# GNN layer 0 on one core: how pair, attribute and permuting items are ordered on PE, where the low one-hots are made, and where the slot tables are built

## What was changed

In the step list, the items of a step are spread by a phase number and sorted, so that pair, attr, perm and rank items alternate; before, a step held its pairs first, then its attrs, then ranks and perms. Pairs may begin at step 8 (before 12), at 1.45 a step; attrs begin at step 17 (before 14), at 1.15 and then 1.6 a step (before 0.6, 1.05, 1.9). The slot tables are built in steps 11 to 15 (before 0 to 5). DVE adds the sum of an item at the start of the item that follows it, whatever its kind; before, the sum of pair q was added within pair q+1 and that of attr j within attr j+1. The one-hot of a pair is made two pairs ahead (before one). Every fourth group of parts 2 to 4 has its low one-hot made on DVE (before none), every third of part 1 and every second of part 0 as before. The attribute one-hots have four buffers (before three). `ps_v` and `ps_c` are now two halves of `ps_w`, and once the permuting is over the attribute sums alternate between `ps_w` and `ps_a`. `ps_g` remains the one window of nearly all pairs.

```diff
@@ by_vector
-        return p == 0 and i % 2 == 0 or p == 1 and i % 3 == 2
+        return i % (2, 3, 4, 4, 4)[p] == 0
@@ steps
-        prep = {0: "tiles", 1: "upto", 2: "pick", 4: "nodes", 5: "slots", 6: "numbers"}
+        prep = {11: "tiles", 12: "upto", 13: "pick", 14: "nodes", 15: "slots", 86: "edges", 87: "firsts", 89: "ends 0",
+                91: "ends 1", 93: "flags", 95: "split"}
...
-            if j >= 12:
-                for _ in range(2):
-                    if pairs <= self.Q and (pairs == self.Q or self.last_gather(pairs) + 2 <= j):
-                        put(j, "pair", pairs)
-                        pairs += 1
-                due += 0.6 if 14 <= j <= 28 else 1.05 if j < 75 else 1.9
-                while due >= 1 and attr < NB + 1:
-                    put(j, "attr", attr)
-                    attr, due = attr + 1, due - 1
+            def put(kind, tasks, phase):
+                items.extend(((k + phase) / len(tasks), kind) + t for k, t in enumerate(tasks))
+
+            pairs_due += 1.45 if j >= 8 else 0.0
+            some = []
+            while pairs_due >= 1 and len(some) < 2 and pairs <= self.Q and (
+                    pairs == self.Q or self.last_gather(pairs) + 2 <= j):
+                some.append((pairs,))
+                pairs, pairs_due = pairs + 1, pairs_due - 1
+            pairs_due = min(pairs_due, 2.0)
+            put("pair", some, 0.1)
+            attr_due += 0.0 if j < 17 else 1.15 if j < 75 else 1.6
...
+            put("attr", some, 0.5)
...
+                put("rank", [(p, k) for k in spread(n + 3, rank_at[p], rank_to[p], j)], 0.7)
...
+                put("perm", [(p, k - 2) for k in spread(groups + 2, perm_at[p], perm_to[p], j)], 0.3)
...
+            plan.append([tuple(t[1:]) for t in sorted(items, key=lambda t: t[0])])
@@ layer0
-    AB, OB, LB = 4, 3, 3
+    AB, OB, LB = 4, 4, 3
...
-        ps_t, ps_v, ps_p, ps_c = psum("ps_t", [P, BANK]), psum("ps_v", [P, BANK]), psum("ps_p", [P, BANK]), psum(
-            "ps_c", [P, BANK])
+        ps_t, ps_p = psum("ps_t", [P, BANK]), psum("ps_p", [P, BANK])
+        ps_w = psum("ps_w", [P, U, BANK // 2])
+        ps_v, ps_c = (ps_w[:, 2 * h:2 * h + 2, :].rearrange("p a w -> p (a w)") for h in range(2))
...
+        order = [task for tasks in steps for task in tasks]
+        late = min(k[1] for k in order[order.index(("loc", NP - 1)):] if k[0] == "attr") + 1
+
+        def attr_bank(j):
+
+            return ps_w if j > late and (j - late) % 2 else ps_a
@@ vector
+            def add_last(task, k):
+
+                if task == "pair" and k < Q:
...
+                    add_src(k, bases2.pop(k))
+                elif task == "attr" and k < NB:
...
+                    add_attr(k, bases.pop(k))
+
+            last = (None, 0)
             for tasks in steps:
                 for task, *which in tasks:
+                    add_last(*last)
+                    last = (task, which[0]) if task in ("pair", "attr") else (None, 0)
                     if task == "pair":
                         q = which[0]
-                        for k in ((0, 1) if q == 0 else (q + 1,)):
+                        for k in ((0, 1, 2) if q == 0 else (q + 2,)):
                             if k < Q:
                                 make_onehot_s(k)
-                        if q:
...
-                            add_src(q - 1, bases2[q - 1])
-                    elif task == "attr":
-                        j = which[0]
-                        if j:
...
-                            add_attr(j - 1, bases[j - 1])
@@ tensor, sum_attr
-                pe.wait_ge(attr_added, j + 1)
-                clear_window(pe, m, ps_a, P + 1)
+                pe.wait_ge(attr_added, j + 1 if j <= late else j)
+                if j == late + 1:
+                    pe.wait_ge(decoded, NP)
+                    pe.wait_ge(chunk_placed, plan.chunk0[NP])
+                bank = attr_bank(j)
+                clear_window(pe, m, bank, P + 1)
```

More of the change, by code:

```diff
@@ L228, in steps @@
         NP = self.NP
-        plan = [[] for _ in range(200)]
-        def put(step, *task):
-            plan[step].append(task)
-        prep = {0: "tiles", 1: "upto", 2: "pick", 4: "nodes", 5: "slots", 6: "numbers"}
-        rank_at = (None, 0, 10, 30, 52)
-        perm_at = (None, 2, 14, 34, 56)
-        perm_to = (None, 9, 28, 51, 74)
-        pairs, attr, due = 0, 0, 0.0
-        for j in range(len(plan)):
-            if j >= 12:
-                for _ in range(2):
-                    if pairs <= self.Q and (pairs == self.Q or self.last_gather(pairs) + 2 <= j):
-                        put(j, "pair", pairs)
-                        pairs += 1
-                due += 0.6 if 14 <= j <= 28 else 1.05 if j < 75 else 1.9
-                while due >= 1 and attr < NB + 1:
-                    put(j, "attr", attr)
-                    attr, due = attr + 1, due - 1
+        plan = []
@@ new lines, in steps @@
+        prep = {11: "tiles", 12: "upto", 13: "pick", 14: "nodes", 15: "slots", 86: "edges", 87: "firsts", 89: "ends 0",
+                91: "ends 1", 93: "flags", 95: "split"}
+        once = {(0, 0): ("count", 0), (1, 0): ("turn", 0), (2, 0): ("loc", 0)}
+        rank_at = (None, 0, 11, 31, 54)
+        rank_to = (None, 1, 14, 34, 57)
+        perm_at = (None, 2, 15, 35, 58)
+        perm_to = (None, 9, 28, 51, 74)
+        for p in range(1, NP):
+            once[max(perm_at[p], 4), p] = ("count", p)
+            once[perm_to[p] + 1, p] = ("turn", p)
+            once[perm_to[p] + 2, p] = ("loc", p)
@@ new lines, in spread @@
+        def spread(count, first, last, j):
+            n = last - first + 1
+            return [k for k in range(count) if first + k * n // count == j]
+        pairs, attr, pairs_due, attr_due, j = 0, 0, 0.0, 0.0, 0
+        while pairs <= self.Q or attr <= NB:
+            items = []
+            def put(kind, tasks, phase):
[9 more added lines that the diff above has]
+            attr_due += 0.0 if j < 17 else 1.15 if j < 75 else 1.6
+            some = []
+            while attr_due >= 1 and attr <= NB:
+                some.append((attr,))
+                attr, attr_due = attr + 1, attr_due - 1
+            put("attr", some, 0.5)
@@ L249, in steps @@
             for p in range(1, NP):
                 n = len(self.chunks[p])
[L251 to L261, removed]
@@ L262, in steps @@
-                if j == perm_to[p]:
[L263 to L269, removed]
-            if j in prep:
[L271 to L280, removed]
+                put("rank", [(p, k) for k in spread(n + 3, rank_at[p], rank_to[p], j)], 0.7)
+                if j == rank_to[p]:
+                    items += [(1.0, "place", p), (1.1, "first", p)]
+                groups = self.group0[p + 1] - self.group0[p]
@@ new lines, in steps @@
+                put("perm", [(p, k - 2) for k in spread(groups + 2, perm_at[p], perm_to[p], j)], 0.3)
+                if j == perm_to[p]:
+                    items.append((1.2, "decode", p))
+                if (j, p) in once:
+                    items.append((0.9,) + once[j, p])
+            if (j, 0) in once:
+                items.append((0.95,) + once[j, 0])
+            if j in prep:
+                items.append((0.45, prep[j]))
+            plan.append([tuple(t[1:]) for t in sorted(items, key=lambda t: t[0])])
@@ L281, in steps @@
+            j += 1
         return plan
@@ L324, in layer0 @@
         pick = sb("pick", [CR, CC, K])
-        upto = m.src_sum[:].rearrange("p n w -> p (n w)")[0:CR, 0:CC * K].rearrange("r (c k) -> r c k", c=CC)
+        upto = m.attr_sum[:].rearrange("p n w -> p (n w)")[0:CR, 0:CC * K].rearrange("r (c k) -> r c k", c=CC)
         spare = m.x1[:].rearrange("p n d -> p (n d)")
@@ L510, in _ @@
             act.wait_ge(preset, PRESET + AB)
-            fill(m.attr_sum[:], (g.NT + U - 1) * (P + 1)).then_inc(attr_added, 1)
+            fill(m.src_sum[:], (g.NT + U - 1) * (P + 1)).then_inc(src_added, 1)
             for n in range(plan.group0[1]):
@@ L530, in _ @@
                         act.wait_ge(picks_ready, CC)
-                        fill(m.src_sum[:], (g.NT + U - 1) * (P + 1)).then_inc(src_added, 1)
+                        fill(m.attr_sum[:], (g.NT + U - 1) * (P + 1)).then_inc(attr_added, 1)
                     elif task == "turn":
@@ L712, in add_attr @@
                 dve.wait_ge(attr_added, j + 1)
-                dve.tensor_tensor(acc, acc, ps_a[:, :, 0:P + 1], ALU.add).then_inc(attr_added, 1)
+                dve.tensor_tensor(acc, acc, attr_bank(j)[:, :, 0:P + 1], ALU.add).then_inc(attr_added, 1)
             def add_src(q, base_no):
@@ L762, in _ @@
             bases, bases2 = {}, {}
+            def add_last(task, k):
+                if task == "pair" and k < Q:
+                    p, at = plan.part_of_pairs(k)
+                    if at % 10 == 0:
+                        found = numbers(nc, dve, m.base2_i, k, min(10, plan.K2[p] // U - at), NT - 1)
```

(41 more changed lines are left out.)

## What the kernel has to compute

```python
def _L0_gnn_ref(x, edge_index, W, b):
    row, col = (edge_index[0], edge_index[1])
    n = x.shape[0]
    agg = jax.ops.segment_sum(x[col], row, num_segments=n)
    deg = jax.ops.segment_sum(jnp.ones((row.shape[0],), dtype=x.dtype), row, num_segments=n)
    agg = agg / (deg[:, None] + 1e-06)
    h = jnp.concatenate([x, agg], axis=1)
    return jax.nn.relu(h @ W + b)
...
    # in layer 1
    loop_sum = jax.ops.segment_sum(edge_attr, dst, num_segments=n)
    cnt = jax.ops.segment_sum(jnp.ones((src.shape[0],), x.dtype), dst, num_segments=n)
...
edge_index = jnp.stack([src, dst])
x = _layernorm(x + _L0_gnn_ref(x, edge_index, L0_gnn_W, L0_gnn_b), axis=-1)
x = _layernorm(x + _L1_gnn_ref(x, edge_index, edge_attr_128, L1_gnn_W_l, ...), axis=-1)
```

## Where the time went without the edit

| | |
|---|---|
| time, median of 3 (us) | 1579.27 (1578.56 to 1580.57) |
| profiled execution, its time (us) | 1578.68 |
| its span (us) | 1576.9 |
| busy: PE / PE weight load | 1181.5 us (75%) / 1031.9 us (65%) |
| busy: DVE / ACT / POOL | 1030.9 (65%) / 946.2 (60%) / 901.9 us (57%) |
| granted TensorE clock, mean | 0.895 |

### One profiled run, no edit

The page is one execution under the profiler, slowest core; times in us unless marked ns, Lnnn a source line. Parts: engine busy times, 40 slices in busy tenths (PEclk is TensorE's granted clock), DMA queues, the critical chain, the costliest instruction groups (busy, mean ns, idle before and its releaser), DMA issues. The chain is left out here.

```text
span 1576.9 us, 30126 instructions
## 1 busy us (share of the span) xinstructions
PE 1181.5 (75%) x8100; PEld 1031.9 (65%) x8113; DVE 1030.9 (65%) x2073; ACT 946.2 (60%) x2641; POOL 901.9 (57%) x896
## 2 busy tenths in 40 slices
PE   7587677677766777676669878887878888888860
PEld 6285566556654776566556678787778777777750
DVE  5644444555445553545556568898898888888866
ACT  5174477437974698645514586566666666666515
POOL 0845374575637564755100576777777777777504
PEclk9999688869887897998999989999999999998975
DMA  2120121222312232434311233333333333333101
GB/s 60 41 60 28 39 72 52 66 71 80 99 55 79 68 101 76 131 109 113 89 33 42 59 111 91 95 100 100 96 102 99 102 95 100 100 103 95 43 0 41
DMA packets 154727, 122.13 MB, mean 77 GB/s; under 512 B 19931, under 2 KB 139960, under 8 KB 154568
## 3 DMA queue, kind: packets, MB, share of 16 engines
q1 hardware_dynamic: 126888, 63.47, 14.0%
q0 software_dynamic: 27680, 56.74, 13.1%
HBM read 116.90 MB, written 3.24 MB: 76 GB/s over the span
## 5 line engine op out<-in xcount | busy, mean ns | idle before, releaser
L469 POOL DMA_INDIRECT gathered<-in_x,row_idx x416 | 422.6, 1016 | 333.4 <-issue 118.3
L1402 POOL DMA_INDIRECT xl<-xl_rows,src_idx x429 | 437.7, 1020 | 142.9 <-issue 128.9
L503 ACT ACTIVATE low<-apart_l,value,minus_value 125x128 f32<-125x128 f32 x373 | 153.9, 482 | 59.2 <-PE ps_v L906 56.6
L1680 PE MATMUL ps_cs<-w_e,attr_t 128*125 128x128 f32 x904 | 184.8, 288 | 0.0
L1681 PE MATMUL ps_cs<-src_sum,onehot_ct 128*125 x904 | 184.5, 288 | 0.0
L985 PE MATMUL ps_g<-gathered,onehot_s 128*128 x1056 | 181.1, 327 | 0.0
L985 PEld LDWEIGHTS ps_g<-gathered,onehot_s 128*128 128x128 f32 x1056 | 166.8, 239 | 6.9 <-issue 0.6
L496 ACT ACTIVATE apart_l<-column,low_f 125x128 f32<-125x128 f32 x373 | 118.8, 388 | 73.3 <-DVEq L634 67.4
L906 PE MATMUL ps_v<-high,low 125*128 125x96 f32 (+2 forms) x850 | 140.2, 333 | 27.9 <-ACT low L503 25.9
L906 PEld LDWEIGHTS ps_v<-high,low 125*128 125x128 f32 x850 | 134.8, 247 | 31.8 <-ACT low L503 28.6
L485 ACT ACTIVATE onehot<-apart 125x512 f32<-125x512 f32 x113 | 71.2, 630 | 136.4 <-PE ps_a L969 134.5
(11 more groups left out here) (316 smaller groups left out, 2310.0 us busy)
## 6 DMA issues: line engine op xcount, KB each, us to landing
attr<-in_ea SPq DMA_DIRECT2D x452, 62.5 KB
attr_c<-in_ea SPq DMA_DIRECT2D x452, 62.5 KB
xl<-xl_rows,src_idx POOLq DMA_INDIRECT x449, 3.0
gathered<-in_x,row_idx POOLq DMA_INDIRECT x416, 2.8
xl_rows<-x_nodes SPq DMA_DIRECT2D x5, 320.0 KB, 2.5
out<-x SPq DMA_DIRECT2D x4, 320.0 KB
out<-x SPq DMA_DIRECT2D x1, 256.0 KB
src_i<-in_src SPq DMA_DIRECT2D x1, 207.5 KB
```

The source lines that it names most:

```text
L469: pool.indirect_dma_start(out=rows[:, k % (RING_G * U), 0:P], out_offset=None, in_=a["x"], in_offset=bass.IndirectOffsetOnAxis(ap=row_idx[ ...
L503: act.activation(low[n % LB][:, u, :], apart_l[:, u, :], ACT.Relu, bias=value[:, t:t + 1], scale=minus_value[:, t:t + 1]).then_inc(low_rea ...
L1402: pool.indirect_dma_start(out=xl[off % RING][:, u, :], out_offset=None, in_=m.xl_rows, in_offset=bass.IndirectOffsetOnAxis(ap=m.src_idx[:, ...
L1680: pe.matmul(out, attr_t[off % 2][:, u, :], m.w_e[:], start=True, stop=False)
```

## Forecast, written ahead of the run

The prediction took a loop between PE and DVE, more than any full engine, to set layer 0. Its terms, 50 + 20 + 10 + 15 - 28 = 67 us, took 1579 to 1512 us, range 1465 to 1560 us.

## On the chip

Faster: a run takes 6.1% less time than it did.

| | before | after |
|---|---|---|
| median (us) | 1578.91 | 1483.25 (1479.44 to 1485.71) |
| ratio | 1 | 0.9391, 95% interval 0.9369 to 0.9414 |
| span of the profiled execution (us) | 1576.9 | 1480.8 |
| layer 0 ends at (us, the reciprocal of `degree`) | 820.0 | 721.5 |
| the rest of the span (us) | 756.9 | 759.3 |

All of the gain lies in layer 0: 820.0 - 721.5 = 98.5 us. The lead grows all along. The five `decode` items came at 38.3, 132.0, 293.3, 456.7 and 615.7 us before and at 38.1, 114.0, 265.7, 415.7 and 561.8 us after. That makes leads of 18, 28, 41 and 54 us at the last four, and 98.5 us at the end. So 54 us were won up to the last `decode`, while parts were still ranked and permuted, and 45 us in the tail after it (204.3 us before, 159.7 us after), in which pairs and attrs are left.

What follows compares the result with a forecast made beforehand.

Steps and rivals of the forecast that it cites:

- first term: Layer 0: ready work put between back-to-back pairs removes 50 of PE's 97.8 us of waiting for the addition to src_sum.
- Attribute waits: Layer 0: 20 of PE's 26.9 us of waits for ps_a go, since the late ones alternate banks.
- Low one-hots, 10 us to go: Dense permuting in layer 0: 10 of PE's 21.1 us of waits go, as a quarter of ACT's groups move to DVE.
- Clock, 15 us to come back: Layer 0: PE gets more even work, so some granted clock comes back, an estimated 15 us.
- The charge of 28 us: Layer 0: about 20 more low one-hot groups on DVE, its stops for PE's sums, and slot tables amid early pairs.
- The forecast of the other side: Layer 0: DVE, waiting for PE's sum of each item, falls into lockstep with PE; 1600 us; chance of slower 0.09.

## Review

### Why the prediction was right

Point by point. "Late adding" is that of the kernel before, the sum of pair q within pair q+1; "prompt adding" is that of the change, each sum at the start of the next item. "The changed kernel" is the one after. "Low one-hots on ACT" means those of parts 2 to 4.

- **The main cause of the measured outcome is the alternation of the items.** Spreading pair, perm, attr and rank items within each step was put alone into the kernel before and took the time from 1580.54 to 1489.86 us (ratio 0.9409, 0.9358 to 0.946); the whole change had 0.9391. Taken out of the variant that has neither the low one-hots on DVE nor the prompt adding, it turned 1503.55 into 1595.99 us, slower than before. With the alternation alone, PE's wait for the addition to src_sum, which frees the window of the pairs, fell from 113.8 to 46.5 us (60 to 840 us). The prediction named this as its first term, work between two pairs, and said the loop between PE and DVE bound the layer. Both held.
- **The other edits partly cancel.** Step by step: the alternation alone 1489.86 us; with earlier pairs, the new pace, later tables and new buffers and banks 1503.55 us; with a quarter of the low one-hots on DVE as well 1467.28 us; with prompt adding as well, which is the changed kernel, 1483.25 us.
- **The wait of PE for the addition to src_sum was 97.8 us between 200 and 810 us, and 50 us of it were to go.** 71.5 us went (26.3 us were left between 200 and 721 us). This term was sized too small. Its reason was also only half right: the prediction put most of the waits down to pairs back to back. By the trace 31 of the 65 waits, with 32 of the 97.8 us, stand directly behind another pair; 28 us stand behind a perm item and 22 us behind ranking work. One of the others: PE waits 1.05 us before a pair that followed an attribute item and two perm items. DVE had stood 2.40 us for a buffer of `high`, then made a one-hot, and only then came to a sum that PE had finished some 3 us earlier. In a grouped step, DVE's own order holds up sums that are ready.
- **Attribute waits, 20 of 26.9 us to go.** The wait for attr_sum is 2.3 us between 120 and 750 us after, so about 25 us went. The banks that alternate late in the layer were not run alone; the alternation alone, with one attribute bank, left 19.1 us. It isn't the prompt adding that removed them: with late adding put back the changed kernel has 3.4 us.
- **Low one-hots, 10 us to go.** This is the term whose effect was most mis-sized. PE's wait for them fell by only 4 us (21.1 to 16.9), and on those terms the estimate looks generous. But putting them back on ACT made the changed kernel 51 us slower (1533.79 us), and PE's wait for them grew to 52.7 us (18.4 us in the changed kernel, 60 to 840 us). In the old order, the same move alone brought 1.2% (ratio 0.9879), about 19 us. With the new order and ACT making them all, ACT was 116.19 of 120 us busy while a part was permuted. What the first trace showed as 54 of 60 us was an engine about to become the limit.
- **Clock, 15 us to come back.** The mean granted clock barely rose: 0.86 before and 0.87 after, each from 200 us to the end of layer 0. (Over the whole layer the column gives 0.87 and 0.86, but it stands at 1.00 from the start to its first fall, whatever the matmuls' durations say.) PE's busy time for the same matmuls of the layer did shrink, by 23 us (587.3 to 564.3). With the alternation alone both moved: 0.90 and 562.8 us. So something came back, of the size that was forecast or more; how much of it shortened the layer was not isolated. The changed kernel has stretches at 0.54 (120 to 180 us) and 0.61 (420 to 480 us), in which parts are ranked; late adding did not lift the first (0.58). The Trainium skill's page "TensorE: Matmul & The Clock Gate", in "Part 1: The HAM clock gate", says that the slow level is the default and that activity releases the faster one; these rows agree in direction, with 0.94 where PE ran 419 matmuls in 60 us and 0.61 where it ran 161.
- **The charge of 28 us for lockstep, one-hots on DVE and the tables.** The lockstep was real. With late adding put back the changed kernel took 1467.28 us, 16 us less; without the low one-hots on DVE, prompt adding cost 30 us (1533.79 against 1503.55). The one-hots on DVE were charged as a cost; with what they spare ACT they are a gain of 36 to 51 us. The tables cost nothing that could be measured: 1503.55 and 1504.32 us with late and early tables.
- **Prompt adding and alternation look like two cures for one ailment.** Grouping the items again cost 92 us with late adding (and the one-hots two pairs ahead, the low ones of parts 2 to 4 on ACT), but only 17 us in the changed kernel, with prompt adding (1499.91 against 1483.25 us). The two grouped kernels, 96 us apart, also differ in the low one-hots. In the old, grouped order moving these was worth 19 us, so most of the 96 us is, by this estimate, the prompt adding; that was not run by itself. Once the order is alternating, late adding is the better one over the whole layer, though not in its tail.
- **The sum.** Predicted 67 us off, to 1512 us with a range of 1465 to 1560; measured 96 us off, at 1483.25 us. The time fell inside the range, but the sum fell short by 29 us. src_sum (71.5 instead of 50) and the low one-hots (10 us, less their share of the charge, where the runs showed 36 to 51) were sized too small. The terms don't add up to the measured time by themselves: the edits act on each other, as the steps above show.
- **The forecast of the other side,** that DVE and PE idle in turn and the time ends at 1600 us, did not come about for the change. A time near it came by another way: with late adding, items grouped and the one-hot two pairs ahead the kernel took 1595.99 us, and PE waited 161.8 us for src_sum.

The table has layer 0 in two halves, each from one profiled run (us).

| kernel | last `decode` at | tail after it | layer 0 ends at | median |
|---|---|---|---|---|
| before | 615.7 | 204.3 | 820.0 | 1578.91 |
| before, with the alternation alone | 545.3 | 190.3 | 735.6 | 1489.86 |
| changed, late adding, low one-hots on ACT | 571.8 | 177.5 | 749.3 | 1503.55 |
| changed, late adding | 530.3 | 175.7 | 706.0 | 1467.28 |
| changed | 561.8 | 159.7 | 721.5 | 1483.25 |
| changed, low one-hots on ACT | 619.9 | 160.0 | 779.9 | 1533.79 |

The low one-hots act on the part up to the last `decode` alone. Prompt adding costs 31 to 48 us there and gives 16 to 18 us back in the tail. To add promptly in the tail only was not run.

What stays open: why late adding with alternating items, with more wait at src_sum (88.6 against 34.6 us), is 31.5 us ahead at the last `decode`. The waits for `place_c` (31.2 to 8.8 us), PE's busy time (1160.8 to 1139.6 us over the span) and POOL's wait for the ring (62.4 to 33.9 us) fell with it, which points to the ranking stretches, where DVE otherwise stands behind each pair; this was not isolated. In the tail the longer wait at src_sum (36.1 against 12.1 us) goes with 16 us more time. The four buffers of attribute one-hots, the one-hot two pairs ahead and the second attribute bank were not run by themselves, nor was prompt adding alone in the old order.

### What to carry to other kernels

When several engines walk one list of items in order, the order within a step is a tuning knob of its own: before adding buffers or banks, put items that use different banks next to each other, and look on the engine that frees the bank at what stands before the freeing instruction, not at its length. Whether to wait for a result promptly depends on the order and on the stretch: here a prompt wait seems to have made up for most of a grouped order, and cost 16 to 30 us in an alternating one, with a gain in the tail. Look at each stretch before keeping it. After each gain look at busy shares by stretch and not over the layer, as an engine at 54 of 60 us was the next limit here, and the worth of relieving it (19 us in the old order, 35 to 51 us in the new) depended on what was mended first. And test the small companions of a change alone: here the other edits of the order and the banks together cost 14 us on top of the alternation.

### What the runs showed of the hardware that was not expected

The granted clock swung between 0.50 and 1.00 inside one layer of one kernel on a single core. In the changed kernel it fell from 1.00 between 122 and 124 us, while PE stood idle for 2.45 us between two small matmuls of the ranking, and was at 0.50 from 124 us on. The same eight matmuls of a pair took 1.06 us before (at 111.58 us) and 1.93 us after it (at 125.80 us).

The clock's column of a profile is not to be trusted before its first fall. With the pairs from step 12, two a step, it gave 1.00 from 120 to 180 us, where the changed kernel has 0.54, with PE busy for about as long (45.94 and 44.11 us). But the eight matmuls of a pair took 1.93 us there too, up to 190 us, and 1.06 us from 192 us on. Had one gone by the column, the two kernels would have seemed to differ in clock where they didn't. The duration of a matmul that recurs all through the kernel is a check on the column.
